# Transformer layer with 16 routed experts: gate and up weights gathered from the float32 tables, only the down weights cast in memory

## What was changed

The tables `gate_d` and `up_d` are gone; the weight gather reads gate and up straight from the float32 inputs (rows of 8192 elements, 32 KB) and converts in the transfer, while down still comes from a bf16 copy in memory. The 16 casts of down are issued one in each unit of the shared expert, after the unit's first step; the first two gathers of stream 0 are issued between them, after cast 12. The two scaled one-hot copies move from GpSimd to ScalarE, behind the odd steps' SiLU.

```diff
@@ -93,7 +93,7 @@
     xn_d = nc.dram_tensor("xn_d", [T, XW // 2], U32, kind="Internal").ap()
     xt_d = nc.dram_tensor("xt_d", [NSPAN, P, 8 * 512], BF16, kind="Internal").ap()
 
-    wb_d = [nc.dram_tensor(n, [NEXP * P, 8 * D], BF16, kind="Internal").ap() for n in ("gate_d", "up_d", "down_d")]
+    down_d = nc.dram_tensor("down_d", [NEXP * P, 8 * D], BF16, kind="Internal").ap()
 
     ctx = contextlib.ExitStack()
     with ctx:
@@ -317,36 +317,22 @@
                 g.dma_start(wsh[1][1], shu[1]).then_inc(s_sw[1][1], 16)
                 g.dma_start(wsh[1][2], shd[1]).then_inc(s_sw[1][2], 16)
 
-                def cast(n):
-                    e, i = divmod(n, 3)
-                    g.dma_start(wb_d[i][e * P:(e + 1) * P, :], (gatew, upw, downw)[i][e * P:(e + 1) * P, :]).then_inc(s_cast, 16)
-
-                def one_hot_tokens(t):
-                    om = ohm[t % 2].rearrange("p (k m) -> p k m", k=TOPK)
-                    mv4 = mov[t % 2].rearrange("p (k v m) -> p k v m", k=TOPK, v=2)
-                    g.wait_ge(s_oh, t + 1)
-                    if t >= 2:
-                        g.wait_ge(s_tab, t - 1)
-                    g.tensor_scalar(mv4[:, :, 0, :], om, pnum1, None, ALU.mult)
-                    g.tensor_scalar(mv4[:, :, 1, :], om, float(t), None, ALU.mult)
-                    g.drain().then_inc(s_mov, 1)
-
-                for n in range(8):
-                    cast(n)
-                g.wait_ge(s_const, 48)
-                for t in range(NT):
-                    one_hot_tokens(t)
-                    cast(8 + t)
-                for n in range(8 + NT, 3 * NEXP):
-                    cast(n)
-
-
-                g.wait_ge(s_widx, 1)
-                g.wait_ge(s_cast, 16 * 3 * NEXP)
-                g.wait_ge(s_sdn, 8 * (TAB.stop))
-                weights(g, last_row, 0, 0, 0)
-                g.wait_ge(s_tab, NT)
-                weights(g, last_row, 0, 0, 1)
+                def first_weights():
+
+                    g.wait_ge(s_widx, 1)
+                    g.wait_ge(s_sdn, 8 * (TAB.stop))
+                    weights(g, last_row, 0, 0, 0)
+                    g.wait_ge(s_tab, NT)
+                    weights(g, last_row, 0, 0, 1)
+
+
+                for e in range(NEXP):
+                    g.wait_ge(s_sgu, 8 * e + 1)
+                    g.dma_start(down_d[e * P:(e + 1) * P, :], downw[e * P:(e + 1) * P, :]).then_inc(s_cast, 16)
+                    if e == 2 * TAB.stop:
+                        first_weights()
+
+                g.wait_ge(s_cast, 16 * NEXP)
 
                 def tile_in(j):
                     for a in range(2):
@@ -406,7 +392,7 @@
 
                 i = BASE[st] + k
                 g.indirect_dma_start(
-                    out=wset[st][n], out_offset=None, in_=wb_d[n],
+                    out=wset[st][n], out_offset=None, in_=(gatew, upw, down_d)[n],
                     in_offset=bass.IndirectOffsetOnAxis(ap=widx[:, i:i + 1], axis=0),
                     bounds_check=last_row, oob_is_err=False).then_inc(s_w[st][n], 16)
 
@@ -697,6 +683,16 @@
                     a.wait_ge(s_m, d + 1)
                     a.copy(msb[:, d * D:(d + 1) * D], bank((4, 6)[d % 2], D)).then_inc(s_me, 1)
 
+                def one_hot_tokens(t):
+
+                    om = ohm[t % 2].rearrange("p (k m) -> p k m", k=TOPK)
+                    mv4 = mov[t % 2].rearrange("p (k v m) -> p k v m", k=TOPK, v=2)
+                    a.wait_ge(s_oh, t + 1)
+                    if t >= 2:
+                        a.wait_ge(s_tab, t - 1)
+                    a.activation(mv4[:, :, 0, :], om, AF.Identity, bias=f32(0.0), scale=pnum1)
+                    a.activation(mv4[:, :, 1, :], om, AF.Identity, bias=f32(0.0), scale=float(t)).then_inc(s_mov, 1)
+
                 def shared_silu(u):
                     for ft in range(8):
                         n = 8 * u + ft
@@ -705,6 +701,8 @@
                             a.wait_ge(s_sgp, n - 1)
                         a.activation(gf[n % 2], bank(2 * (ft % 2)), AF.Silu, bias=f32(0.0),
                                      scale=f32(1.0)).then_inc(s_ssi, 1)
+                        if ft % 2 == 1 and 0 <= slot_of(u, ft) < NT:
+                            one_hot_tokens(slot_of(u, ft))
 
                 for u in range(2 * NSPAN):
                     shared_silu(u)
```

## The program it belongs to

```python
xn = _layernorm(x)                                   # x: (8, 4096, 1024) float32
# attention over features: scores of q and k are summed over the tokens
z = einsum('byq,byk->bkq', q, k) / sqrt(d)           # 16 heads, d = 64
z = einsum('byz,bvy->bvz', softmax(z), v)
attn = merge_heads(z) @ Wo.T
# mixture of experts: E = 16, F = 1024, 4 experts a token
topk_idx, tw = _route(xn, router_w, bias)            # groups of 4 experts, 2 groups kept
h = einsum('td,edf->etf', xn, gate_w)
u = einsum('td,edf->etf', xn, up_w)
y = einsum('etf,efd->etd', silu(h) * u, down_w)
routed = einsum('etd,te->td', y, combine)            # combine: tw at the chosen experts
sh = silu(xn @ sh_gate_w) * (xn @ sh_up_w) @ sh_down_w   # shared expert, width 2048
return x + attn + routed + sh
```

## Where the time went without the edit

| what | value |
|---|---|
| time before, median of 3 runs (range) | 3274.37 us (3270.22 to 3281.66) |
| the profiled execution's own time | 3276.06 us |
| its span, slowest core (cores 3213.1 to 3274.5) | 3274.5 us |
| busy: PE, DVE, ACT, POOL | 84%, 24%, 19%, 25% |
| PE idle before L537 (`table`), released by POOL's queue at L332 | 195.4 us |
| PE idle before L571 (`shared_down`), released by DVE at L821 | 71.8 us |
| PE idle before L553 (`shared_up`), released by DVE at L804 | 66.8 us |
| GpSimd's DMA queue (q0): bytes, share of 16 DMA engines' time | 360.60 MB, 60.0% |
| HBM read, written | 825.77 MB, 217.84 MB |

### Profiler output for the unedited kernel

How to read it: one execution, slowest core, us unless ns; L and a number is a source line. 1 busy time by engine, 2 the same in 40 slices (tenths; PEclk the granted TensorE clock), 3 DMA queues, 4 the chain that set the end, 5 groups by cost and what they waited for, 6 DMA issues and landing times.

```text
span 3274.5 us, 48855 instructions; the slowest of 8 cores (3213.1 to 3274.5 us)
## 1 busy us (share of the span) xinstructions
PE 2756.2 (84%) x18776; PEld 1788.2 (55%) x18950; DVE 784.7 (24%) x1676; ACT 617.4 (19%) x1142; POOL 803.5 (25%) x680
## 2 busy tenths in 40 slices
PE   2588759585858488299999999999999999999997
PEld 1343324232323243046777777767767777777775
DVE  2444102121111111012222222222222222222222
ACT  2532000000000000012222222222222222222221
POOL 0000000222121220003333343334333333343331
PEclk7899879897979799699999999999999999999999
DMA  8869972898989899955565554554574647445743
GB/s 189 258 154 149 120 127 71 116 148 115 141 122 130 133 136 124 124 220 140 148 149 144 153 137 92 143 149 77 145 223 73 150 75 220 79 73 79 219 74 59
DMA packets 100480, 440.25 MB, mean 134 GB/s; under 512 B 39952, under 2 KB 40208, under 8 KB 86928
## 3 DMA queue, kind: packets, MB, share of 16 engines
q0 software_dynamic: 74944, 360.60, 60.0%
q1 hardware_dynamic: 25312, 76.52, 7.5%
HBM read 825.77 MB, written 217.84 MB: 319 GB/s over the span
## 4 chain that ended last, share of the span: by engine, by line
PE 71%; issue 10%; another core or an unknown queue 7%; POOLq 3%; DMA 3%; DVE 1%; POOL 1%; ACT 1%; SPq 1%; DVEq 0%; ACTq 0%
PE pheap L616 33%; PE pheap L635 16%; PE pheap L571 9%; PE pheap L553 7%; POOLq L332 3%; DMA heap<-x 3%; PE pheap L598 2%; POOL heap L331 1%; PE pheap L423 1%; PE pheap L487 1%; PE pheap L528 1%; SPq L260 0%; ACT heap L646 0%; ACT heap L725 0%
## 5 line engine op out<-in xcount | busy, mean ns | idle before, releaser
L616 PE MATMUL pheap<-heap 128*128 128x256 bf16 x10112 | 1129.2, 274 | 35.1 <-DVE heap L842 31.2
L616 PEld LDWEIGHTS pheap<-heap 128*128 128x128 bf16 x10112 | 990.6, 98 | 177.4 <-issue 42.5
L635 PE MATMUL pheap<-heap 128*128 128x512 bf16 x2449 | 541.5, 379 | 4.2
L553 PE MATMUL pheap<-heap 128*128 128x512 bf16 x2003 | 480.6, 400 | 69.8 <-DVE heap L804 66.8
L842 DVE TENSOR_TENSOR heap<-pheap,heap 128x256 bf16<-128x256 f32 x632 | 267.7, 425 | 893.3 <-ACT heap L725 868.7
L366 POOL DMA_INDIRECT out<-heap x158 | 252.3, 1597 | 640.8 <-DMA out<-heap 500.8
L725 ACT ACTIVATE heap<-pheap 128x256 bf16<-128x256 f32 x632 | 241.9, 384 | 884.9 <-PE pheap L616 843.6
L571 PE MATMUL pheap<-heap 128*128 128x512 bf16 x1506 | 346.3, 391 | 73.9 <-DVE heap L821 71.8
L635 PEld LDWEIGHTS pheap<-heap 128*128 128x128 bf16 x2528 | 244.0, 98 | 279.7
L553 PEld LDWEIGHTS pheap<-heap 128*128 128x128 bf16 x2048 | 210.4, 103 | 334.0 <-issue 115.3
L571 PEld LDWEIGHTS pheap<-heap 128*128 128x128 bf16 x1536 | 154.1, 100 | 265.4 <-issue 93.9
(11 more groups left out here) (133 smaller groups left out, 1105.0 us busy)
## 6 DMA issues: line engine op xcount, KB each, us to landing
heap<-x SPq DMA_DIRECT2D x64, 512.0 KB, 10.2
gate_d<-gatew POOLq DMA_DIRECT2D x16, 2048.0 KB, 22.6
up_d<-upw POOLq DMA_DIRECT2D x16, 2048.0 KB, 22.2
down_d<-downw POOLq DMA_DIRECT2D x16, 2048.0 KB, 22.0
out<-heap SPq DMA_DIRECT2D x32, 512.0 KB, 14.0
xn_d<-heap SPq DMA_DIRECT2D x33, 256.0 KB, 5.7
xt_d<-heap SPq DMA_DIRECT2D x8, 1024.0 KB, 8.4
heap<-xt_d SPq DMA_DIRECT2D x8, 1024.0 KB, 17.5
```

What stands on the lines that cost most here:

```text
L553: mm = t.matmul(bank(b + i), wsh[h][i][:, c * FF + ft * P:c * FF + (ft + 1) * P], xs[sp % 2][:, c * 512:(c + 1) * 512], start=(c == 0), st ...
L616: mm = t.matmul(bank(ft % 2, MT, MT * i), ww[:, c * FF + ft * P:c * FF + (ft + 1) * P], xT[j % 2][:, c * MT:(c + 1) * MT], start=(c == 0), ...
L635: mm = t.matmul(bank(b + half), gp[j % 2][:, f * MT + a * P:f * MT + (a + 1) * P], wd[:, f * D + half * 512:f * D + half * 512 + 512], sta ...
```

## On the chip

Change in run time: -7.3%.

The changed kernel takes 3037.28 us (median; 3030.87 to 3042.45), 0.927 of the kernel before, 95% interval 0.924 to 0.930. The forecast was 3040 us. Runs disturbed on one die are left out of every comparison; the experiments ran on two chips where the kernel before took at least 3312 and 3276 us, so they are compared by ratio and by the length of stages.

A forecast was written before the change was run, and what follows sets the result against it. TensorE was taken to bound both halves, starved in the shared-expert stage. The sum was 3274 - 330 (shared stage) + 100 (routed loop) = 3044 us; predicted 3040 us, range 2930 to 3190, faster 0.89.

The forecast's parts named there:

- The shared stage, forecast 330 us shorter: Shared-expert stage: 32 casts removed, 16 spaced, copies on ScalarE; 1179 us becomes about 850 us.
- its 370 us: Shared-expert stage before: waiting left of 1179 us after 786 us of matmuls and about 20 us of table steps.
- ScalarE, a fifth busy there: Shared-expert stage: ScalarE, said to be a fifth busy, takes over the one-hot copies from GpSimd.
- The reading of the 195 us of table waits: Shared-expert stage: 195 us of waiting put down to one-hot copies that GpSimd makes between two cast issues.
- The routed stage, forecast 100 us longer: Routed loop: gate and up now converted in the gather, delaying store-adds at some 15 expert changes; 100 us back.
- The price of one change of expert: Routed loop: three bf16 loads and first store-add took 24.4 us; a change should take about 12 us more.
- 5 to 8 us of each of 15 changes: Routed loop: time put on each of some 15 expert changes, collisions of streams included; 100 us together.
- The path: Routed loop: adds queue behind loads; with three result buffers ScalarE and VectorE need one at 2592, get it near 2597.
- The rival named as strongest: Routed loop: gathers convert at 22.6 us each, 15 changes cost about 330 us, ending at 3275 us; slower given 0.08.

## Review

### Why the prediction was right, and which terms were off

**The main cause.** Shared stretch (slowest core of each run) by number and order of the casts, with the one-hot copies on ScalarE:

| | in a burst | spaced over the stage |
|---|---|---|
| 48 casts | 1394 us | 1075 us |
| 16 casts | 941 us | 791 us |

(The shared stretch runs from the first matmul of the shared expert to the first transpose of the routed stage.) The kernel before had 1180 to 1191 us over its cores, with 48 casts that its own copies on GpSimd slowed: on core 7, 196 us of waiting for the table of slots, each table step behind a landing cast, and 138 us of waiting for VectorE, which had no residual rows. The change took out 32 casts and spaced the rest: the stretch became 791 us, and the kernel's time 7.3% shorter. A cast of 2 MB takes about 21.8 us where casts follow each other, so 48 of them fill some 1040 us, more than the 791 us that TensorE needs; while they queue, the residual rows that end each span come late, since the DMA engines then move one 4 KB packet of residual rows for each 32 KB packet of a cast (last section). The move of the copies explains little of the gain: put back on GpSimd in the changed kernel, they cost 3 to 23 us of that stretch, and moved alone, with all 48 casts kept, they made the kernel 5.8% slower.

**The shared stage, forecast 330 us shorter: 398 us on core 7.** The mechanism held, the term was 68 us too small. The three waits (for the table of slots 196 us, at `shared_down` 69 us, at `shared_up` 69 us, 334 us together) went to nothing. The other 65 us are the clock: in the kernel before, where TensorE kept stopping, the granted clock averaged 0.84 to 0.89 over the parts of this stage, so it was part of the time at 1.2 GHz instead of 2.4 GHz, and the matmuls were busy 856 us; without stops it was 1.00, all at 2.4 GHz, and they were busy 791 us. The forecast had this clock loss in its 370 us without naming it, because it took as waiting whatever exceeded the matmuls at their fast 219 ns and the table steps, 806 us together. It was too small because it left 44 us of waiting that did not stay (850 us for 806 us of work), put the work 15 us too high, and counted the stage from 310.0 us, some 10 us behind its first matmul. Its "ScalarE, a fifth busy there" is the share of the whole span (19%); in this stage ScalarE was busy 79 of 1190 us, so the argument stands.

**The reading of the 195 us of table waits** was half right. The forecast put them down to the one-hot copies that GpSimd makes between two cast issues, and did not say what held the copies. It was the casts, but not by blocked issues: with no copies between them 48 casts were issued in 24 us. It was the `drain` behind each pair of copies. Timeline of GpSimd in the kernel before, core 2:

```profile
586.71 0.52 POOL L322 DMA_DIRECT2D gate_d<-gatew  x1 [13.05 <-issue]
587.26 1.87 POOL L330 TENSOR_SCALAR heap<-heap 128x632 bf16<-128x632 bf16 x1
589.11 1.88 POOL L331 TENSOR_SCALAR heap<-heap 128x632 bf16<-128x632 bf16 x1
605.70 0.52 POOL L322 DMA_DIRECT2D up_d<-upw  x1 [14.72 <-issue]
```

The copies end at 591.0 us, the drain lets the next cast go at 605.7 us, 19 us after the one before, and TensorE's table step starts then too (605.3 us). The cast issued at 586.7 us landed at 605.1 us, and behind every cast among the copies the engine went on 0.6 to 0.9 us after its landing. So each table step waited for a cast to land, and the next cast for that drain; with no new cast ahead of it, the drain took 0.3 us.

**The routed stage, forecast 100 us longer: 160 us on core 7.** The price of one change of expert was right: about 12 us more was forecast, and the loads and the first add took 34.4 us instead of 24.4 us, 42 us instead of 31.5 us (with bf16 rows) where changes follow each other. What was mis-sized is how much of it TensorE feels: 5 to 8 us of each of 15 changes was forecast, collisions of streams included; core 7 had 13 changes, and its wait at the result buffers grew by 130 us (31 to 162 us), 10 us each. Nine of the thirteen come in threes, in consecutive tiles of the three streams: a change with none close before it cost TensorE 3 to 11 us, one behind another 15 to 19 us. There no slack is left to hide in, since GpSimd's queue needs 42 us a tile and TensorE 21.8 us. Of the other 30 us, some 10 are waits at the first routed tile. The stops also pull the granted clock down, to 0.83 around one such three against 1.00 between them, and TensorE's busy time in the stage grew by the last 20 us (1732 to 1752 us). On core 2, whose rows the forecast used and which has no three, the stage grew by 108 us.

The path was named as the three result buffers; on core 7 that was the nearest wait, not the limit. With seven buffers the wait for them fell from 161.7 to 13.8 us and 142.3 us of waiting for token gathers took its place; only cores with fewer or no such threes gained, 34 us by the median of all cores. The Trainium skill (DMA: Bandwidth & Descriptors, Two DMAs through the same engine are not ordered) says that descriptors of one queue start in order on a DMA engine. The trace agrees: the add issued behind the loads lands 25 us after its issue, and some 7 us where no load stands ahead.

**The sum.** -398 + 160 + 2 (a later start) = -236 us on core 7, forecast -230 us. The two terms were both too small, by 68 and 60 us, and cancelled; that the total came within 3 us was luck and says nothing of the terms. The slowest core also changed, from core 2 to core 7; core 2 alone became 289 us shorter (3274.5 to 2985.1 us). With bf16 rows for all three gathers beside the 16 spaced casts (those of down in place of gate and up) the kernel took 2915 us; the float32 gathers cost 144 us by the median of the cores, against the 398 us won in the shared stage.

**The rival named as strongest**, gathers no faster than casts in memory (22.6 us each) and 22 us held at every change, fell: gate and up together added 10 us to a change (34.4 us instead of 24.4 us).

### What to carry to other kernels

Preparatory transfers are costed by the time that they fill (number times the 21.8 us of one) against the length of the stage they hide in, and spaced so that the small transfers that end each step get through (with small packets they fare worst beside a backlog); 16 of them in a burst still cost 150 us here. Before something slow is taken out of a queue, ask what it was throttling. Where loads, adds and gathers share one queue, more buffers cover a single late round and only move the wait where late rounds follow each other: seven result buffers instead of three shortened the routed stage by 34 us at the median core, and not on the two slowest. There the time of the queue for one round counts against the time of the tile. A total that comes out right is no check of its terms; each stage is.

### What the runs showed of the hardware that was not expected

- A drain on GpSimd behind a cast that the engine had just issued held it 7 to 20 us, until 0.4 to 0.9 us after that cast had landed (the eight casts among the copies put back on GpSimd, and those among the copies of the kernel before); without a new cast, 0.3 us.
- GpSimd issued 48 casting transfers of 2 MB in 24 us without being held; by the medians they landed 490 to 530 us later. The issue itself did not slow the engine.
- A 512 KB store on the SyncE queue landed after 2.9 us by the median beside spaced single casts, and after 40.6 us with three casts in each unit. The Trainium skill (DMA: Bandwidth & Descriptors, Queues, rings and completion order) says that each DMA engine takes the queues in turn, a packet at a time. The trace agrees: with all 48 casts in one burst, the store issued at 385.0 us (core 6) landed 140.6 us later, and in that time the engines moved 560 packets of GpSimd's queue and 560 of the SyncE queue. The casts' data packets were of 32 KB and the residual rows' of 4 KB, so equal turns came to 104 and 14 GB/s.
